# The last piece of g computed in two halves around the scores of unit 1, and a small DVE difference behind two more maxima

### What does this kernel compute?

```python
# layer 1, for each image: xf is 128 channels x 1024 pixels
phi   = w_phi @ xf + b_phi[:, None]             # 64 x 1024
theta = (w_theta @ xf + b_theta[:, None]).T     # 1024 x 64
g     = (w_g @ xf + b_g[:, None]).T             # 1024 x 64
y     = softmax(theta @ phi, axis=-1) @ g
x1    = (w_mask @ y.T + b_mask[:, None]) + xf
# layer 2, on x1 (128 x 1024)
q = w1b @ relu(w1a @ x1 + b1a) + b1b            # 16 x 1024
k = w2b @ relu(w2a @ x1 + b2a) + b2b
S = softmax(q.T @ k, axis=-1)                   # 1024 x 1024
out = x1 + x1 @ S.T
```

### Which lines change?

`g_values(2)` now issues two of its four chunks, then the scores of quarter 0 and unit 1 follow, and a new step `rest_of_g` issues the other two chunks; the semaphore that tells ACT of the finished piece goes with the last of them. The copy of the piece by ACT stays behind the exponential of unit 1, as before. On DVE `own_first`, the difference of the first maxima of quarter 0, is no longer issued right after the low parts of theta and phi but behind the maxima of the two natural scores that follow them.

```diff
--- before.py
+++ after.py
@@ -47,7 +47,7 @@
 
 STEPS = [
     ("st", 0, 0), ("g", 0), "nat", ("g", 1), "nat", ("values", 0, 0), ("negmax", 0, 1), "nat", "nat", ("g", 2),
-    ("st", 0, 1),
+    ("st", 0, 1), ("rest_of_g", 2),
     ("st", 0, 2), ("values", 0, 1), "nat", "nat",
     ("st", 0, 3), ("values", 0, 2), ("combine", 1, 0), ("negmax", 1, 0), "nat", ("values", 0, 3),
     ("st", 1, 0), "nat",
@@ -344,14 +344,22 @@
                 mm(post[ring][:, P:2 * P], bias(B_G).to_broadcast([P, P]),
                    w_value[:, W_MASK:W_MASK + P], start=True, stop=True).then_inc(made["fold"], 1)
 
+            def g_chunks(p, some):
+                ring, first = POST_RING["g", p], PIECES[p].start // P
+                for c in some:
+                    last = mm(post[ring][:, chunk(c)], x_sb[:, chunk(first + c)], w_gm[:, :], start=True, stop=True)
+                return last
+
             def g_values(p):
-                ring = POST_RING["g", p]
                 pe.wait_ge(fold_ready, 1)
-                take(post_left[ring], (g_ready, p + 1))
-                first, stop = PIECES[p].start // P, PIECES[p].stop // P
-                for c in range(first, stop):
-                    last = mm(post[ring][:, chunk(c - first)], x_sb[:, chunk(c)], w_gm[:, :], start=True, stop=True)
-                last.then_inc(made["g"], 1)
+                take(post_left[POST_RING["g", p]], (g_ready, p + 1))
+                if p < 2:
+                    g_chunks(p, range(2)).then_inc(made["g"], 1)
+                else:
+                    g_chunks(p, range(2))
+
+            def rest_of_g(p):
+                g_chunks(p, range(2, 4)).then_inc(made["g"], 1)
 
             def nat_of_unit(u):
                 ring = NAT_RING["nat", u]
@@ -480,7 +488,8 @@
                 mm(post[ring][:, :QUART], w_qk[:, :P], hid[:, quart(t)], start=True, stop=True).then_inc(made["q"], 1)
 
             part = {"nat": nat_scores, "negmax": spread_negmax, "st": st_scores, "values": values, "turn": turn,
-                    "conv": conv, "k": keys_of_second, "q": queries_of_second, "g": g_values}
+                    "conv": conv, "k": keys_of_second, "q": queries_of_second, "g": g_values,
+                    "rest_of_g": rest_of_g}
             for _ in range(WARM_UP):
                 mm(nat[0][:, 0:P], zeros, zeros, start=True, stop=True)
             pe.wait_ge(first_loaded, 16)
@@ -755,6 +764,7 @@
                     theta_low(1)
                     phi_low(2)
                     theta_low(2)
+                if (name, *of) == ("max", FIRST_UNITS + 3):
                     own_first()
                 if (name, *of) == ("combine", 1, 0):
                     dve.wait_ge(wqk_rounded, 1)
```

### What did one profiled run look like?

One profiled execution on the slowest core, in us unless ns is written; L12 is line 12 of the kernel. 1 busy time (PEld: TensorE's weight loads), 2 busy tenths in 40 slices (PEclk: granted clock), 3 DMA queues, 4 the chain that ended last, 5 costly groups with the idle time before them and its releaser, 6 DMA issues.

```text
span 68.1 us, 1378 instructions; the slowest of 8 cores (67.4 to 68.1 us)
## 1 busy us (share of the span) xinstructions
PE 64.3 (94%) x476; PEld 60.6 (89%) x476; DVE 43.3 (64%) x103; ACT 38.9 (57%) x85; POOL 8.0 (12%) x18
## 2 busy tenths in 40 slices
PE   5999999989999999999999999999999999999940
PEld 5988898978999999999998999999888999999930
DVE  1007699998986409990299547911998869957050
ACT  3507768193253496557785759678737656636300
POOL 6804254930000000000000000000000000000000
PEclk9999999999999999999999999999999999999999
DMA  0762810000000000000000000000000000021202
GB/s 0 180 208 41 337 45 0 0 0 10 0 0 0 0 0 0 0 0 10 5 5 0 0 0 0 0 10 0 0 0 0 0 0 10 0 87 67 77 0 77
DMA packets 1812, 1.99 MB, mean 29 GB/s; under 512 B 205, under 2 KB 1678, under 8 KB 1806
## 3 DMA queue, kind: packets, MB, share of 16 engines
q1 hardware_dynamic: 1662, 1.84, 8.5%
q10 hardware_dynamic: 144, 0.07, 0.5%
HBM read 1.38 MB, written 0.52 MB: 28 GB/s over the span
## 4 chain that ended last, share of the span: by engine, by line
PE 89%; DVE 6%; ACT 1%; issue 1%
PE acc L446 39%; PE nat L382 11%; PE st L421 6%; PE st L419 5%; PE st L417 5%; PE nat L485 5%; PE acc L334 3%; PE post L465 3%; PE post L393 2%; DVE first_max L642 2%; PE nat L393 2%; PE post L446 2%; PE post L457 2%; PE post L353 1%; DVE phi_one L617 1%; DVE res L713 1%
## 5 line engine op out<-in xcount | busy, mean ns | idle before, releaser
L540 ACT ACTIVATE probs<-st 128x512 f32<-128x512 f32 x32 | 19.1, 597 | 13.7 <-PE st L419 8.8
L642 DVE TENSOR_REDUCE part_max<-nat 128x1 f32<-128x512 f32 x28 | 18.4, 685 | 2.1 <-PE nat L382 1.7
L446 PE MATMUL acc<-g_val,probs 128*128 128x129 f32 x128 | 17.1, 276 | 0.3 <-ACT probs L540 0.3
L446 PEld LDWEIGHTS acc<-g_val,probs 128*128 128x128 f32 x128 | 16.1, 191 | 1.0 <-issue 0.5
L446 PE MATMUL acc<-v_val,probs 128*128 128x129 f32 x112 | 15.3, 275 | 0.0
L446 PEld LDWEIGHTS acc<-v_val,probs 128*128 128x128 f32 x112 | 13.9, 191 | 0.2
L417 PE MATMUL st<-theta,phi 128*128 128x256 f32 x32 | 9.0, 302 | 0.0
L419 PE MATMUL st<-theta_max,phi_one 65*128 65x256 f32 x30 | 7.8, 283 | 0.0
L421 PE MATMUL st<-q,k 128*128 128x256 f32 x32 | 7.1, 304 | 0.0
L382 PE MATMUL nat<-k,q 128*128 128x512 f32 x16 | 6.5, 446 | 0.0
L728 DVE TENSOR_TENSOR hid<-hid_f,hid 64x256 fp32r<-64x256 f32 x4 | 1.7, 422 | 7.0 <-ACT hid_f L507 7.0
(11 more groups left out here) (91 smaller groups left out, 86.4 us busy)
## 6 DMA issues: line engine op xcount, KB each, us to landing
x_sb<-x_dram SPq DMA_DIRECT2D x4, 128.0 KB, 2.9
xt<-x_turned_dram SPq DMA_DIRECT2D x1, 512.0 KB, 3.2
out_dram<-res SPq DMA_DIRECT2D x3, 128.0 KB, 1.8
w_late<-late_dram SPq DMA_DIRECT2D x1, 192.0 KB, 3.4
out_dram<-res SPq DMA_DIRECT2D x2, 64.0 KB, 1.7
w_first<-w_dram ACTq DMA_DIRECT2D x1, 68.0 KB, 2.7
w_value<-value_dram SPq DMA_DIRECT2D x1, 65.0 KB
```

Of the source, the lines that this page charges most:

```text
L446: last = mm(sums_of(n, c), probs[t, u][:, i, chunk(c)], value[:, 2 * u + i, :], start=clears, stop=u == units[-1] and i == 1, skip_group_c ...
L540: run(probs[t, u][:, :, :], st[n % 2][:, :].rearrange("p (m n) -> p m n", m=2), ACT.Exp).then_inc(probs_ready, 1)
L642: vec.reduce_max(to, nat[NAT_RING["nat", n]][:, :], AX.X, negate=negate).then_inc(part_max_ready, 1)
```

### How long did it take before?

| what | value |
|---|---|
| time, median of 3 runs | 70.1 us (70.02 to 71.9) |
| the profiled execution, its own time | 69.94 us |
| its span, first to last instruction | 68.1 us (all cores 67.4 to 68.1) |
| granted TensorE clock, all cores | 1.000 |
| busy: PE | 64.3 us, 94% |
| busy: DVE | 43.3 us, 64% |
| busy: ACT | 38.9 us, 57% |
| busy: GpSimd (POOL) | 8.0 us, 12% |
| chain that ended last | PE 89%, DVE 6%, ACT 1%, issue 1% |

### What did the forecast say?

TensorE, 94% busy, was taken to bound the kernel; values starting 0.3 to 0.35 us earlier, with the moved difference keeping that gain, summed to 0.35 us off, carried to the end: 69.75 us, range 69.4 to 70.1 us.

### Faster or slower?

Change in run time: -0.32%.

| | before | after |
|---|---|---|
| median of 20 runs | 70.07 us | 69.86 us |
| ratio to before, 95% interval | | 0.9968 (0.9957 to 0.998) |
| span of the profiled execution | 68.1 us | 68.1 us |
| PE, DVE, ACT busy | 94, 64, 57% | 95, 63, 57% |

The account below looks back on a forecast made before the run.

Parts of the forecast that it names:

- Where TensorE waited and that the wait goes: TensorE's only group wait behind the first microseconds: 0.30 us before the values of quarter 0, unit 1, released by their exponential.
- part of this: Two natural scores at 15.18 us, 0.70 us start to start, would give back some gain if DVE stayed as it was.
- Start about 0.4 us earlier: Scores of unit 1: with half of the eight matmuls of g behind them, they and their exponential come 0.4 us earlier.
- The values start 0.3 to 0.35 us earlier: Values of unit 1 on TensorE: start near 13.95 instead of 14.30 us.
- The difference moved behind two maxima: On DVE: moving the difference brings those maxima forward by the 0.4 us it occupied at 13.80 us.
- The combination 0.1 to 0.45 us earlier: DVE's combination at 17.02 us, which TensorE needs next: earlier by this much, as the difference is short or again 0.48 us.
- Carried to the end: The 0.35 us gained lasts to the kernel's end, since PE waits hardly anywhere behind.
- The sum of 0.35 us: Total predicted saving for the whole kernel, 0.35 us off.
- The strongest way to the other side: Difference again 0.48 us, next maxima held back, an added matmul switch costing 0.08 us: nothing won, 70.2 us; no own chance given.
- the factor on ACT: ACT's factor, which a difference again lasting 0.48 us would hold back along with the next maxima.
- The extra switch between kinds of matmul: On TensorE: one more change between matmul kinds costs 0.08 us (0.36 against 0.28).

### Why was the prediction right, and where its sizes were off?

**The main cause, in one statement.** Times here are counted in the traces from the common matmul, the first natural score behind the spread of quarter 0's second maxima (11.44 us in the trace before, 11.60 us after). Two chains lead to the spread of quarter 1's maxima, which TensorE works through before it can go on, and they ended within 0.02 us of each other before. One goes from the start of the values of unit 1 through the first natural score behind them and two maxima; from start to start it takes 2.93 to 2.94 us. The other goes from the start of the maxima behind the difference, through the score bank they free and the scores of unit 3; it takes 3.04 us. Before, they gave 2.86 + 2.93 = 5.79 and 2.77 + 3.04 = 5.81 us, and 5.81 us was measured. The split shortens the first by 0.24 us, the move of the difference the second by 0.41 us, and what is left is the first: 2.62 + 2.93 = 5.55 us, as measured. With the split alone the second chain stood (5.81 us; kernel 0.9993 of before, 0.997 to 1.0015), with the move alone the first (5.79 us; 0.9989 of before, 0.9973 to 1.0005), and both together gave 0.9968 (0.9957 to 0.998). The intervals nearly touch, but the traces part the kernels: the next natural score behind the spread starts at 6.00 us before, 5.95 with the split alone, 6.00 with the move alone and 5.76 with both. With five redundant waits of TensorE taken out besides, the values start 0.19 us earlier again (2.43 us), and the second chain sets the spread once more: by the first it would come at 5.36 us, it comes at 5.54 us, 0.22 us behind the end of the combined maxima. The second takes 3.17 us there (2.37 to 5.54), 0.13 us more than elsewhere, of which 0.08 us lies between the first two matmuls of the scores of unit 3; why is open.

**Where TensorE waited and that the wait goes: right.** The prediction took the 0.30 us in front of the values of unit 1 as what bounded the stretch; that wait is gone. The values still start 0.14 us behind the end of the exponential, but TensorE now works until then: the last of the scores ahead of them starts 0.13 us before them. That it bounded the stretch alone did not hold: the second chain ended 0.02 us behind the first, where the prediction saw a loss of "part of this" only.

**"Start about 0.4 us earlier" for the scores of unit 1: the term that was mis-sized.** They started 0.23 us earlier (1.35 to 1.12 us behind the common matmul). The prediction counted only the matmuls of g in front of them, and left out what their own queue has to go through. The queue of weight loads is held until 0.80 us, about 0.04 us behind the end of the low part of theta for the second piece of pixels (0.77 us), and then has two more semaphore instructions, 0.11 us each, for which nothing is left to wait. That is so in the kernel before and in all made from it in which these waits stand, whether four, six or eight matmuls of g stand ahead. Before, the eight matmuls of g covered it; half of them do not. With five redundant waits taken out of the source, three instructions fewer by the page, two of them behind that point, the scores started 0.20 us earlier still, 0.43 us ahead of before, about what the prediction had wanted. With a third chunk of g ahead of them they started within 0.02 us of where they start with two. The Trainium skill's Perfetto Trace Analysis, section Identifying Dependency Chains, says that an instruction that waits on several engines may get separate semaphore instructions ahead of it; the trace agrees, with four of them ahead of these scores.

With that term as forecast the sum would still have missed: the kernel with fewer waits has its values 0.43 us ahead of before, and its last reciprocal on DVE only 0.30 us (54.05 to 53.75).

**"The values start 0.3 to 0.35 us earlier": 0.24 us, for the same reason.** The exponential starts 0.23 us earlier and ends at 14.08 us after the change, with the values 0.14 us behind its end; before, they started 0.15 us behind it. The low part of theta that the values wait for ended at 13.93 us and was not the last. TensorE's own work ends with the exponential here, but would not hold the values by itself: with three chunks of g ahead and one behind, its last scores of unit 2 started 0.21 us earlier than in the changed kernel (2.28 against 2.49 us behind the common matmul), and the values still began at 2.64 us.

**The difference moved behind two maxima: the direction right, its weight understated, its length not explained.** The prediction took the split as the gain and the move as what keeps "part of this" from being given back. It keeps nearly all: with the split alone 0.02 us of 0.22 us is left at the last reciprocal on DVE, near the kernel's end (54.03 against 54.05 us before and 53.83 us after). The prediction left open whether the difference is short or again 0.48 us long. It was 0.15 us. Its 0.48 us had been a wait for GpSimd: before, the difference ended at 14.28 us and GpSimd's additions at 14.27 us, and with the split and the second addition held back until the difference is done it took 0.16 us in its old place and the kernel was as fast as the changed one, 0.9955 (0.9943 to 0.9967) of before.

**The combination 0.1 to 0.45 us earlier: right in its range, 0.24 us.** The prediction bounded it by the length of the difference. What sets it after the change is the first natural score behind the values of unit 1: DVE idles 0.30 us in front of the two maxima until that score is there.

**Carried to the end: right.** From the next natural score behind the spread to the last reciprocal every kernel measured takes 48.05 to 48.08 us.

**The sum of 0.35 us against 0.22 us measured** is the mis-sized first term (0.4 for 0.23 us), with nothing added by the second. The forecast of 69.75 us came within 0.11 us of the 69.86 us measured, but its range, 69.4 to 70.1 us, would have held a kernel no faster than before as well (70.07 us): by the time alone it proves little, and the places in the traces carry the verdict. The strongest way to the other side did not come: the difference was short, and the factor on ACT, held until 15.35 us, delayed nothing: the next exponential started at 16.34 us, after a wait of 0.49 us for its scores. The extra switch between kinds of matmul is there (0.36 us for the first of the scores of unit 2, against 0.29 us before), but in that time TensorE would have waited for the exponential, as the kernel with three chunks ahead shows.

### What carries over to other kernels?

Where two chains end together, a change to one of them alone can measure as nothing, as both did here; try them together before either is dropped, and tell them apart by a common instruction in the trace rather than by the kernel's time. A tiny instruction with a duration three times that of its like may hold a wait, as the difference did (0.48 against 0.15 us): look at what ended in the same moment on the other engines, and consider moving that instead. Splitting work to bring something forward also takes away the cover under which its waits were gone through, so count the waits in front of it, and how many stand behind the one that comes last.

### What did the runs show of the hardware?

A DVE tensor_tensor of 128 x 2 elements, both inputs in SBUF, took 0.48 to 0.49 us while GpSimd's tensor_tensor from SBUF was under way, ending within about 0.02 us of it, and 0.15 to 0.16 us otherwise. A DVE scalar_tensor_tensor that reads one input from PSUM (the low part of theta, 64 x 512) took 0.74 to 0.75 us beside the same addition and 0.74 to 0.75 us with GpSimd idle (the second addition held back), so the addition did not lengthen it. The Trainium skill's SBUF — State Buffer, section Who interferes with whom, says that DVE and GpSimd share a port pair under an exclusive lock, that a tensor_tensor with both inputs in SBUF contends with GpSimd's reads, and that a tensor_reduce never does. For the tensor_tensor the traces agree, by these numbers. A tensor_reduce from SBUF (128 x 6 elements to 128 x 2) took 0.16 us in the trace before with a copy on GpSimd starting 0.04 us into it (11.02 and 11.06 us); a like one with GpSimd idle took 0.16 us too (17.02 us). No run sets one inside the addition.

In TensorE's queue of weight loads, semaphore instructions that follow each other stood 0.105 to 0.106 us apart here where nothing was left to wait for, and the first load started 0.08 us behind the last of them. Two of them, behind the wait that came last, cost 0.20 us (scores 1.12 against 0.92 us behind the common matmul) once the matmuls ahead were too short to hide them: four matmuls of g took 0.36 us, eight 0.81 us. The changed kernel's profile shows no idle time of TensorE there, since the modelled ends of the matmuls before cover it; only the starts of the matmuls, 0.58 us apart and not 0.38 us, and the semaphore instructions give it away.
